# Second layer's transformer: feed-forward padded to 384 columns on chip, floor by a maximum over pairs, values of even slots projected in odd slots

## The chip, the cores and the metric

One core of one Trainium2 chip runs the whole kernel. The metric is the time of one execution on the device in microseconds, the median of several runs.

## What is computed

Four layers follow one another over 4 x 512 tokens of 128 features; each is `x = x + attention(norm(x)) * silu(ffn(norm(x)))`. The change touches only the "ffn" of the one with index 2, which is itself a transformer of six layers with 16 heads of 64 and a window of 32:

```python
qkv = shift_tokens(x) @ Wqkv                       # 128 -> 3 * 1024
q = l2norm(q) * qs ; k = l2norm(k) * ksc           # t / max(|t|, 1e-12), per head
q, k = rotary(q), rotary(k)                        # with position-dependent scale
attn = softmax(mask(q k^T * 8))                    # own block of 32 keys and the one before it
x1 = x + (attn @ v) @ Wo
h = layernorm(shift_tokens(x1)) * g + b
a, gate = split(h @ W1 + b1)                       # 128 -> 2 * 341
x = x1 + (a * gelu(gate)) @ W2 + b2                # 341 -> 128
```

In the code this stage is `t2`, the layer of index 2; the title counts its transformer as the second layer's.

## The kernel before

The stage is the function `transformer32`. The 2048 tokens are 16 tiles of 128 rows, and the 16 heads are two groups of 8, so one layer is 32 units of work (tile and group) and the six layers are 192. A unit is called G or n. All engines walk through the same list of slots; in slot s, four units are in work at once: `now` = s (scores, softmax, weighing), `turn` = s + 1 (queries and keys transposed), `mid` = s + 2 (keys rotated on GpSimd), `ahead` = s + 3 (projected, squared, summed, normalised, queries rotated). In even slots the head outputs of a tile are mixed (`tail`) and the feed-forward ends (`last`); in odd slots the sum and norm are turned and gate and up are computed (`ffn`). A pair of slots is one tile.

The order on each engine is written out by hand; engines meet through semaphores only, and each engine works its list strictly in order. One unit's q, k and v land in three PSUM banks `wa`; a bank is claimed again when the unit before it has been read (`claim`). All transposes share two banks `T` in turn (`turn_bank`).

TensorE (L1152 and below), in an odd slot: `score`, `project q`, `turn_sum`, `project k`, `turn_qk q`, `turn_p`, `project v`, `weigh`, `turn_qk k`, `turn_norm`, `turn_o`, `gate_up`. In an even slot: `score`, `project q`, `project k`, `turn_qk q`, `project v`, `turn_p`, `down`, `turn_qk k`, `weigh`, `mix_heads`, `turn_o`. Lines of the profile: project L1055, score L1070 and L1077, turn_p L1085, turn_qk L1093, weigh L1104, turn_o L1112, mix_heads L1123, turn_sum L1129, turn_norm L1133, gate_up L1142, down L1149.

ScalarE, in each slot: square of q (L1205), exponentials (L1213), square of k, copies of turned queries (L1232) and probabilities (L1229), logarithm and exponential for the reciprocal roots (L1217, L1219), copies of turned keys (L1237), the turned norm (L1226, odd), values (L1244), heads (L1240), and in odd slots a table load (L1247), three gelus (L1251) and a table load back (L1253).

VectorE: maximum and subtraction (L1345, L1347), gating (L1326), sums of squares (L1299), the floor of the sums (L1303, `tensor_scalar` with 1e-24), reciprocal and head outputs (L1370, L1372), normalisation of q and k (L1310). GpSimd: four operations for each rotation (L999 to L1001, L1010 or L1016) and one power (L1006).

SP's queue issues eight moves a unit (L957), which lay the values out for the window, after `v_in` of the unit and `weighed` of the unit two before. It also loads each layer's weights (L937 to L954). The feed-forward is 341 wide, in chunks of 128, 128 and 85 columns (`HC`).

Of the kernel before, what the change touches and what calls it, by code (L numbers as in the profile page):

```python
# [20 lines left out]
P = 128  # L21
# [758 lines left out]
def transformer32(nc, g, dram, name, depth, heads, hid, wqkv, qs, ks, wo, ln_g, ln_b, w1, b1, w2, b2):  # L780
# [31 lines left out]


    wa_job, T_job, T_list = {}, {}, []
    for even, now, turn, mid, ahead, tail, ffn, last in slots():
        for kind, n in (("q", ahead), ("k", ahead), ("v", ahead)):
            if n is not None:
                wa_job[kind, n] = len(wa_job)
        for kind, n in (("q", turn), ("p", now), ("k", turn), ("o", now), ("gate", ffn), ("up", ffn)):
            if n is not None:  # L820
                T_job[kind, n] = len(T_list)
                T_list.append((kind, n))

    with Stage(nc, name) as st:
        w_qkv = st.sb("w_qkv", [P, 2, 3 * INNER])
        w_o = st.sb("w_o", [P, 2, heads // 2, DIM])
        w_1 = st.sb("w_1", [P, 2, 2 * hid])
        w_2 = st.sb("w_2", [P, 2, NH, DIM])
# [13 lines left out]
        sq = st.sb("sq", [P, 2, 8, HD])  # L842
        ssq = st.sb("ssq", [P, 2, 16])
        logs = st.sb("logs", [P, 2, 16])
# [31 lines left out]
        c_in = st.sem("c_in")  # L876
        zeroed = st.sem("zeroed")
        resid_in = st.sem("resid_in")
        v_moved = [st.sem(f"v_moved{i}") for i in range(2)]
# [50 lines left out]
        with nc.Block() as block:  # L930
            @block.sync
            def _(sp):
                def load(l):
# [9 lines left out]
                    sp.dma_start(w_o[:, z, :, :], wo[l].rearrange("(c p) n -> p c n", p=P)).then_inc(sem, 16)  # L943
                    sp.dma_start(w_1[:, z, :], w1[l]).then_inc(sem, 16)
                    sp.dma_start(lng[:, z, :], ln_g[l:l + 1].rearrange("a p -> p a"), allow_slow_non_contiguous=True).then_inc(sem, 16)
# [10 lines left out]
                def move(dst, src, sem):  # L956
                    sp.dma_start(dst.rearrange("p j d -> p (j d)"), src).then_inc(sem, 16)  # L957

                load(0)
                sp.wait_ge(zeroed, 4)  # L960
                for G in range(TG):
# [57 lines left out]
            def _(pe):  # L1019
                def claim(kind, n):  # L1020

                    if n:
                        if kind == "v":
                            pe.wait_ge(v_in.sem, v_in.at(n - 1))
                        else:
                            pe.wait_ge(normed.sem, normed.at(n - 1, 1 if kind == "q" else 2))
                    return wa[:, wa_job[kind, n] % 3, :]

# [106 lines left out]
                def gate_up(t):  # L1135
                    l = layer_of(t)
                    pe.wait_ge(lnT_in.sem, lnT_in.at(t, 1))
                    for half, kind in ((1, "gate"), (0, "up")):
                        bank = turn_bank(kind, t)
                        for c, (at, size) in enumerate(HC):  # L1140
                            lo = half * hid + at
                            m = pe.matmul(bank[0:size, c * P:(c + 1) * P], w_1[:, l % 2, lo:lo + size], lnT[:, :], start=True, stop=True)  # L1142
                        m.then_inc(T_up.sem, 1)

                def down(t):
                    l = layer_of(t)
                    pe.wait_ge(h_in.sem, h_in.at(t, NH))
                    for c, (at, size) in enumerate(HC):
                        m = pe.matmul(fT, w_2[0:size, l % 2, c, :], hT[0:size, c, :], start=(c == 0), stop=(c == NH - 1))  # L1149
                    m.then_inc(f_up.sem, 1)  # L1150

                for even, now, turn, mid, ahead, tail, ffn, last in slots():  # L1152
# [42 lines left out]
            def _(act):  # L1195
                act.activation(resid[0:64, :, 0:SEQ], xnT[0:64, :].rearrange("p (b s) -> p b s", b=BATCH), ACT.Copy).then_inc(resid_in, 1)
                act.activation(resid[64:P, :, 1:SEQ + 1], xnT[64:P, :].rearrange("p (b s) -> p b s", b=BATCH), ACT.Copy).then_inc(resid_in, 1)
                act.wait_ge(zeroed, 4)

                def square(kind, n):  # L1200
                    r = 0 if kind == "q" else 1
                    act.wait_ge(wa_up.sem, wa_up.at(wa_job[kind, n]))
                    if n:
                        act.wait_ge(summed.sem, summed.at(n - 1, r + 1))
                    act.activation(sq[:, r].rearrange("p h d -> p (h d)"), wa[:, wa_job[kind, n] % 3, :], ACT.Square).then_inc(squared.sem, 1)  # L1205

# [8 lines left out]
                def roots(n):  # L1215
                    act.wait_ge(floored.sem, floored.at(n))
                    act.activation(logs[:, n % 2, :], ssq[:, n % 2, :], ACT.Ln, scale=LIFT).then_inc(logged.sem, 1)  # L1217
                    act.wait_ge(logged.sem, logged.at(n))
                    act.activation(inv[:, n % 2, :], logs[:, n % 2, :], ACT.Exp, scale=-0.5).then_inc(inved.sem, 1)  # L1219
# [22 lines left out]
                def copy_v(n):  # L1242
                    act.wait_ge(wa_up.sem, wa_up.at(wa_job["v", n]))
                    act.activation(vn[:, n % RV, :, :, 0:HD], wa[:, wa_job["v", n] % 3, :].rearrange("p (j r d) -> p r j d", j=4, r=2), ACT.Copy).then_inc(v_in.sem, 1)  # L1244

                def gelus(t):
                    act.preload_act_table_set("gelu_and_others")  # L1247
                    l = layer_of(t)
                    bank = turned("gate", t)
                    for c, (at, size) in enumerate(HC):  # L1250
                        act.activation(gg[0:size, c, :], bank[0:size, c * P:(c + 1) * P], ACT.Gelu,  # L1251
                                       bias=b_1[0:size, l % 2, 1, c:c + 1]).then_inc(gelu_in.sem, 1)
                    act.preload_act_table_set("natural_log_exp_and_others")  # L1253

                act.preload_act_table_set("natural_log_exp_and_others")
                for even, now, turn, mid, ahead, tail, ffn, last in slots():
# [22 lines left out]
                    if ffn is not None:  # L1279
                        gelus(ffn)  # L1280

            @block.vector
            def _(v):
                v.memset(resid[64:P, :, 0:1], 0.0).then_inc(resid_in, 1)
                v.wait_ge(c_in, 2 * 16)

# [9 lines left out]
                def sums(kind, n):  # L1296
                    r = 0 if kind == "q" else 1
                    v.wait_ge(squared.sem, squared.at(n, r + 1))
                    v.tensor_reduce(ssq[:, n % 2, 8 * r:8 * r + 8], sq[:, r], X, ALU.add).then_inc(summed.sem, 1)  # L1299

                def floor(n):
                    v.wait_ge(summed.sem, summed.at(n, 2))
                    v.tensor_scalar(ssq[:, n % 2, :], ssq[:, n % 2, :], 1e-24, None, ALU.max).then_inc(floored.sem, 1)  # L1303

                def normalise(kind, n):
                    r, read = (0, q_rot) if kind == "q" else (1, k_rot)
                    v.wait_ge(inved.sem, inved.at(n))
                    if n:
                        v.wait_ge(read.sem, read.at(n - 1, 3))
                    v.scalar_tensor_tensor(out=qn[:, r], in0=spread(inv[:, n % 2, 8 * r:8 * r + 8], 2, HD), scalar=LIFT ** 0.5,  # L1310
                                           in1=wa[:, wa_job[kind, n] % 3, :].rearrange("p (h d) -> p h d", h=8),
                                           op0=ALU.mult, op1=ALU.mult).then_inc(normed.sem, 1)
# [8 lines left out]
                def gated(t):  # L1321
                    l, j = layer_of(t), T_job["up", t]
                    v.wait_ge(T_up.sem, T_up.at(j))
                    for c, (at, size) in enumerate(HC):
                        v.wait_ge(gelu_in.sem, gelu_in.at(t, c + 1))
                        v.scalar_tensor_tensor(out=hT[0:size, c, :], in0=T[0:size, j % 2, c * P:(c + 1) * P], scalar=b_1[0:size, l % 2, 0, c:c + 1],  # L1326
                                               in1=gg[0:size, c, :], op0=ALU.add, op1=ALU.mult).then_inc(h_in.sem, 1)

# [2548 lines left out]
```

## Time and profile before

| | us |
|---|---|
| median of 3 runs | 3893.35 |
| lowest, highest | 3887.17, 3898.36 |
| the profiled execution's own time | 3903.03 |
| its span, first to last instruction | 3901.3 |
| from the first instruction of this stage to the next stage, about | 1457 to 3260 |

A timeline row gives start, duration, engine, line, operation, what it writes and reads, and the count of merged instructions; in brackets stands how long the engine was idle before it and what ended that. Durations of neighbouring instructions overlap somewhat, since the engines are pipelined; what counts is the distance from start to start. PE is TensorE's products, PEld its weight loads, DVE is VectorE, ACT ScalarE, POOL GpSimd, SPq the queue of SyncE.

### The profile page before, as it was taken

To read this page: it belongs to the slowest core of one execution; us is meant where nothing else is said; L and a number is where in the kernel's file an instruction comes from. 1 tells how busy PE (TensorE), PEld (TensorE's weight loads), DVE (VectorE), ACT (ScalarE), POOL (GpSimd) and SP (SyncE) were. 2 spreads that over 40 slices of the span, in tenths; PEclk is the share of its full clock that TensorE was granted. 3 is DMA by queue.
4 is the path that set the end of the run, shared out by engine and by line. 5 is a ranking of instruction groups with operands and counts; after the bars stand their busy time and mean duration, and the time that the engine had idled before them with its cause. 6 is when DMAs were issued, how large, how long until landed. Compare 5 with 4: busy or idle time off the path is not lost. (4 is left out here: it accounts for less than half of the span.)

```text
span 3901.3 us, 124853 instructions
## 1 busy us (share of the span) xinstructions
PE 3535.7 (91%) x52653; PEld 2416.1 (62%) x52653; DVE 2444.6 (63%) x5150; ACT 2288.7 (59%) x4664; POOL 2084.5 (53%) x2227
## 2 busy tenths in 40 slices
PE   7996999998999988999999999999999996968885
PEld 4664555544566655766676666676676775846664
DVE  4446445512566646777777777677677775568885
ACT  2233555522455555766776676676676775457775
POOL 2003000000121128888888888888888884177773
PEclk9997999999899999999999999999999997989997
DMA  1000000010000003112112211211211111121010
GB/s 27 2 3 24 1 1 1 1 31 7 1 2 2 2 18 85 48 49 70 47 48 60 58 48 46 73 47 45 72 48 46 47 48 25 31 79 24 21 24 20
DMA packets 155562, 130.09 MB, mean 33 GB/s; under 512 B 53592, under 2 KB 144768, under 8 KB 154112
## 3 DMA queue, kind: packets, MB, share of 16 engines
q1 hardware_dynamic: 155008, 122.09, 12.0%
q8 instruction: 422, 6.91, 0.8%
q14 instruction: 132, 1.08, 0.1%
HBM read 31.93 MB, written 3.54 MB: 9 GB/s over the span
## 5 line engine op out<-in xcount | busy, mean ns | idle before, releaser
L1055 PE MATMUL t_wa<-t_w_qkv,t_resid 128*128 128x512 f32 x1152 | 606.6, 627 | 16.2 <-DMA t_scales<-in_L_ffn_k_scale 11.8
L999 POOL TENSOR_TENSOR t_ra<-t_qn,t_rot 128x512 f32<-128x512 f32 x384 | 490.1, 1276 | 179.3 <-DVE t_qn L1310 175.4
L1205 ACT ACTIVATE t_sq<-t_wa 128x512 f32<-128x512 f32 x384 | 227.6, 593 | 172.8 <-PE t_wa L1055 171.7
L3037 DVE TENSOR_REDUCE a_nmax<-a_A 128x2 f32<-128x1024 f32 (+3 forms) x256 | 206.1, 823 | 126.9 <-PE a_A L2935 124.6
L1345 DVE TENSOR_REDUCE t_nmax<-t_S 128x8 f32<-128x512 f32 x192 | 132.8, 692 | 238.1 <-PE t_S L1077 232.7
L1000 POOL TENSOR_TENSOR t_rb<-t_qn,t_rot 128x256 f32<-128x256 f32 x384 | 279.8, 729 | 0.0
L1001 POOL TENSOR_TENSOR t_rb<-t_qn,t_rot 128x256 f32<-128x256 f32 x384 | 279.6, 728 | 0.0
L3030 POOL TENSOR_SCALAR_AFFINE_SELECT a_pt<-a_pt 128x512 f32<-128x512 f32 x128 | 79.7, 634 | 371.9 <-ACT a_pt L3010 371.9
L1299 DVE TENSOR_REDUCE t_ssq<-t_sq 128x8 f32<-128x512 f32 x384 | 261.1, 683 | 17.9 <-ACT t_sq L1205 12.7
L1310 DVE SCALAR_TENSOR_TENSOR t_qn<-t_inv,t_wa 128x512 f32<-128x512 f32 x384 | 249.7, 680 | 13.0 <-POOL t_rb L1001 5.7
L1055 PEld LDWEIGHTS t_wa<-t_w_qkv,t_resid 128*128 128x128 f32 x1152 | 186.7, 195 | 113.9 <-issue 88.2
L1093 PEld LDWEIGHTS t_T<-ident,t_ra 128*128 128x128 f32 x1536 | 185.1, 143 | 115.7 <-issue 104.3
L1016 POOL TENSOR_TENSOR t_ra<-t_ra,t_rb 128x512 f32<-128x512 f32 x192 | 246.0, 1281 | 15.0
L1010 POOL TENSOR_TENSOR t_ra<-t_ra,t_rb 128x512 f32<-128x512 f32 x192 | 244.0, 1271 | 15.1
L3010 ACT ACTIVATE a_pt<-a_B 128x512 f32<-128x512 f32 (+1 forms) x384 | 176.5, 528 | 118.6 <-PE a_B L2946 118.6
L1093 PE MATMUL t_T<-ident,t_ra 128*128 128x128 f32 x1536 | 240.1, 279 | 0.7 <-ACT t_gg L1251 0.5
L2455 POOL COPY a_rep<-a_rden 128x512 f32<-128x512 f32 x32 | 19.6, 613 | 390.9 <-DVE a_rden L2484 390.9
L1123 PE MATMUL t_misc<-t_oT,t_w_o 128*128 128x128 f32 x1536 | 198.9, 283 | 0.9 <-DVE t_resid L1334 0.9
L1104 PEld LDWEIGHTS t_S<-t_vw,t_pT 64*32 64x32 f32 x9216 | 132.4, 106 | 91.9 <-issue 91.7
L1077 PE MATMUL t_S<-t_kT,t_qT 64*32 64x64 f32 x12288 | 169.5, 223 | 20.4 <-issue 20.4
L1123 PEld LDWEIGHTS t_misc<-t_oT,t_w_o 128*128 128x128 f32 x1536 | 180.6, 193 | 10.3 <-issue 1.4
L2946 PE MATMUL a_B<-a_Q,a_K 32*128 32x384 f32 (+3 forms) x1024 | 183.0, 453 | 1.0 <-ACT a_pt L3010 0.6
(498 smaller groups left out, 9340.0 us busy)
## 6 DMA issues: line engine op xcount, KB each, us to landing
t_vw<-t_vn SPq DMA_DIRECT2D x768, 66.0 KB
t_vw<-t_vn SPq DMA_DIRECT2D x672, 33.0 KB
t_w_qkv<-in_L_ffn_Wqkv SPq DMA_DIRECT2D x6, 1536.0 KB, 6.6
t_v<-t_vn SPq DMA_DIRECT2D x56, 132.0 KB, 2.8
t_vw<-t_nothing SPq DMA_DIRECT2D x96, 33.0 KB
t_w_o<-in_L_ffn_Wo SPq DMA_DIRECT2D x6, 512.0 KB
f_h<-t_L_ffn_h_w SPq DMA_DIRECT2D x2, 1024.0 KB, 7.5
t_w<-in_L_ffn_W SPq DMA_DIRECT2D x6, 341.0 KB
```

Source lines behind the costliest of these rows:

```text
L999: pool.tensor_tensor(ra[:, n % 2, r], qn[:, r], spread(cos, 1, 8), ALU.mult).then_inc(done.sem, 1)
L1000: pool.tensor_tensor(rb[:, n % 2, r, :, 0:32], qn[:, r, :, 32:64], spread(sin[:, 0:32], 1, 8), ALU.mult).then_inc(done.sem, 1)
L1001: pool.tensor_tensor(rb[:, n % 2, r, :, 32:64], qn[:, r, :, 0:32], spread(sin[:, 32:64], 1, 8), ALU.mult).then_inc(done.sem, 1)
L1010: pool.tensor_tensor(ra[:, mid % 2, 1], ra[:, mid % 2, 1], rb[:, mid % 2, 1], ALU.add).then_inc(k_roped.sem, 1)
L1016: pool.tensor_tensor(ra[:, ahead % 2, 0], ra[:, ahead % 2, 0], rb[:, ahead % 2, 0], ALU.add).then_inc(q_roped.sem, 1)
L1055: pe.matmul(bank, resid[:, b, lo:lo + P], w_qkv[:, l % 2, at:at + 512], start=True, stop=True).then_inc(wa_up.sem, 1)
L1093: m = pe.transpose(bank[:, j * P:(j + 1) * P], ra[:, n % 2, r, 2 * j:2 * j + 2, :].rearrange("p h d -> p (h d)"), ident[:, :])
L1123: m = pe.matmul(yT, w_o[:, l % 2, c, :], oT[:, c // 4, c % 4, :], start=(c == 0), stop=(c == 4 * NG - 1))
L1205: act.activation(sq[:, r].rearrange("p h d -> p (h d)"), wa[:, wa_job[kind, n] % 3, :], ACT.Square).then_inc(squared.sem, 1)
L1299: v.tensor_reduce(ssq[:, n % 2, 8 * r:8 * r + 8], sq[:, r], X, ALU.add).then_inc(summed.sem, 1)
L1310: v.scalar_tensor_tensor(out=qn[:, r], in0=spread(inv[:, n % 2, 8 * r:8 * r + 8], 2, HD), scalar=LIFT ** 0.5, in1=wa[:, wa_job[kind, n] % ...
L3037: v.tensor_reduce(nmax[:, u % 2, t, :].rearrange("p (j e) -> p j e", e=32)[:, 2 * pair:2 * pair + 2, 0], A[:, 2 * pair:2 * pair + 2, 0:(t ...
```

## The change

Three things are altered in `transformer32`, and nothing elsewhere.

The feed-forward is computed as three full chunks of 128. `w_1` gets room for 384 columns for each half, `w_2` and `b_1` are used to their full 128 rows; the padding is set to zero by three memsets of GpSimd ahead of its others. The first loads of weights wait until all seven memsets are done.

The floor writes into a tile of its own: the sums of squares stand in `ssq[..., 0]`, the constant 1e-24 in `ssq[..., 1]`, and a `tensor_reduce` with maximum over the last axis takes the place of the `tensor_scalar`.

The values of the unit that an even slot projected (`ahead` there) are projected in the odd slot behind it, where the same unit is `mid`, ahead of `weigh`. The odd slot's own values (`ahead`) are projected after `turn_norm`, ahead of `turn_o`. On ScalarE the first copy stands ahead of `roots`, the second behind `copy_o` and ahead of the gelus.

```diff
+    def values(even, mid, ahead):
+        return [] if even else [n for n in (mid, ahead) if n is not None]
...
-        w_1 = st.sb("w_1", [P, 2, 2 * hid])
+        w_1 = st.sb("w_1", [P, 2, 2, NH * P])
...
-        ssq = st.sb("ssq", [P, 2, 16])
+        ssq = st.sb("ssq", [P, 2, 16, 2])
+        floor_ssq = st.sb("floor_ssq", [P, 2, 16])
...
+                sp.wait_ge(zeroed, 7)
                 load(0)
-                sp.wait_ge(zeroed, 4)
...
+                pool.memset(w_1[:, :, :, hid:NH * P], 0.0).then_inc(zeroed, 1)
+                pool.memset(w_2[:, :, NH - 1, :], 0.0).then_inc(zeroed, 1)
+                pool.memset(b_1[:, :, :, NH - 1], 0.0).then_inc(zeroed, 1)
                 pool.memset(vn[:, :, :, :, :], 1.0).then_inc(zeroed, 1)
...
-                        for c, (at, size) in enumerate(HC):
-                            lo = half * hid + at
-                            m = pe.matmul(bank[0:size, c * P:(c + 1) * P], w_1[:, l % 2, lo:lo + size], lnT[:, :], start=True, stop=True)
+                        for c in range(NH):
+                            m = pe.matmul(bank[:, c * P:(c + 1) * P], w_1[:, l % 2, half, c * P:(c + 1) * P], lnT[:, :], start=True, stop=True)
...
                     if even:
-                        if ahead is not None:
-                            project("v", ahead)
                         if now is not None:
                             turn_p(now)
...
                         if now is not None:
                             turn_p(now)
-                        if ahead is not None:
-                            project("v", ahead)
+                        if mid is not None:
+                            project("v", mid)
                         if now is not None:
                             weigh(now)
...
                         if ffn is not None:
                             turn_norm(ffn)
+                        if ahead is not None:
+                            project("v", ahead)
                         if now is not None:
                             turn_o(now)
...
+                    if not even and mid is not None:
+                        copy_v(mid)
                     if ahead is not None:
                         roots(ahead)
...
-                    if ahead is not None:
-                        copy_v(ahead)
                     if now is not None:
                         copy_o(now)
+                    if not even and ahead is not None:
+                        copy_v(ahead)
                     if ffn is not None:
                         gelus(ffn)
...
+                v.memset(ssq[:, :, :, 1], 1e-24).then_inc(limits, 1)
+                v.wait_ge(limits, 1)
...
-                    v.tensor_scalar(ssq[:, n % 2, :], ssq[:, n % 2, :], 1e-24, None, ALU.max).then_inc(floored.sem, 1)
+                    v.tensor_reduce(floor_ssq[:, n % 2, :], ssq[:, n % 2, :, :], X, ALU.max).then_inc(floored.sem, 1)
```

`down`, the gelus and the gating lose their `0:size` limits in the same way.

## Rows read from the trace of the kernel before

**Rows 1.** The page, part 1: busy time, share of the span, instructions.
```profile
PE 3535.7 (91%) x52653; PEld 2416.1 (62%) x52653; DVE 2444.6 (63%) x5150; ACT 2288.7 (59%) x4664; POOL 2084.5 (53%) x2227
```

**Rows 2.** Stretches, one pair: length, PE, PEld, DVE, ACT, POOL busy, clock, DMA share, GB/s.
```profile
2525.50:2543.60 18.10, 17.73 (x354) 12.69 (x353) 13.38 (x30) 13.05 (x26) 16.12 (x18) 1.00 0.19 48
```

**Rows 3.** Timeline of ScalarE, end of an odd slot and start of the even one.
```profile
2529.81 0.60 ACT L1237 ACTIVATE t_kT<-t_T 128x512 f32<-128x512 f32 x1 [0.80 <-PE t_T L1093]
2530.31 0.45 ACT L1226 ACTIVATE t_lnT<-t_misc,t_lnb,t_lng 128x128 f32<-128x128 f32 x1
2530.65 0.60 ACT L1244 ACTIVATE t_vn<-t_wa 128x512 f32<-128x512 f32 x1
2531.13 0.61 ACT L1240 ACTIVATE t_oT<-t_T 128x512 f32<-128x512 f32 x1
2531.75 1.28 ACT L1247 ACT_TABLE_LOAD   x1
...
2535.73 0.62 ACT L1213 ACTIVATE t_p<-t_p 128x512 f32<-128x512 f32 x1
```

**Rows 4.** Timeline of TensorE's products, the same pair.
```profile
2525.49 0.27 PE L1129 MATMUL t_misc<-ident,t_resid 128*128 128x128 f32 x1
2525.60 1.02 PE L1055 MATMUL t_wa<-t_w_qkv,t_resid 128*128 128x512 f32 x2
2526.46 0.60 PE L1093 MATMUL t_T<-ident,t_ra 128*128 128x128 f32 x4
...
2529.61 0.27 PE L1133 MATMUL t_misc<-ident,t_ln 128*128 128x128 f32 x1
...
2530.22 0.66 PE L1112 MATMUL t_T<-ident,t_o 128*128 128x128 f32 x4 [0.33 <-DVE t_o L1372]
...
2535.80 1.02 PE L1055 MATMUL t_wa<-t_w_qkv,t_resid 128*128 128x512 f32 x2
2536.66 0.60 PE L1085 MATMUL t_T<-ident,t_p 128*128 128x128 f32 x4
...
2539.09 2.05 PE L1123 MATMUL t_misc<-t_oT,t_w_o 128*128 128x128 f32 x16
2541.09 0.65 PE L1112 MATMUL t_T<-ident,t_o 128*128 128x128 f32 x4
```

**Rows 5.** VectorE's floor by its line (ns min/median/max), and VectorE and GpSimd around one.
```profile
L1303 DVE TENSOR_SCALAR t_ssq<-t_ssq x192: 174/396/1316, 1471.0 to 3242.8; 128x16 f32<-128x16 f32 x192
...
2539.45 0.61 DVE L1303 TENSOR_SCALAR t_ssq<-t_ssq 128x16 f32<-128x16 f32 x1
...
2540.34 0.69 DVE L1372 TENSOR_TENSOR t_o<-t_S,t_rden 128x512 f32<-128x512 f32 x1
...
2538.77 1.26 POOL L1010 TENSOR_TENSOR t_ra<-t_ra,t_rb 128x512 f32<-128x512 f32 x1
```

**Rows 6.** Groups by line and shape: busy us, mean ns of one, idle before.
```profile
L1142 PEld LDWEIGHTS t_T<-t_lnT,t_w 128*128 128x128 f32 x728 | 94.9, 190 | 34.9 <-ACT t_oT L1240 24.1 <-ACT t_lnT L1226 10.5
...
L1142 PEld LDWEIGHTS t_T<-t_lnT,t_w 128*85 128x85 f32 x364 | 48.2, 155 | 0.0
```

**Rows 7.** Timelines at the start of the stage: SP's queue, GpSimd, TensorE.
```profile
1457.13 0.33 SPq L937 DMA_DIRECT2D t_w_qkv<-in_L_ffn_Wqkv  x1
...
1459.81 0.33 POOL L988 MEMSET t_nothing<- 128x264 f32 x1
...
1463.73 0.11 POOL L990 MEMSET t_resid<- 128x4 f32 x1
...
1465.92 4.51 PE L1055 MATMUL t_wa<-t_w_qkv,t_resid 128*128 128x512 f32 x6 [11.81 <-DMA t_scales<-in_L_ffn_k_scale]
```

**Rows 8.** TensorE's waits and clock: a first slot, its stretch, a key projection after a long hole.
```profile
1493.29 0.66 PE L1112 MATMUL t_T<-ident,t_o 128*128 128x128 f32 x4 [1.03 <-DVE t_o L1372]
...
1485.00:1500.00 15.00, 12.79 (x309) 7.80 (x310) 10.07 (x17) 8.76 (x19) 14.69 (x16) 1.00 0.11 28
...
2452.16 1.91 PE L1055 MATMUL t_wa<-t_w_qkv,t_resid 128*128 128x512 f32 x2
```

More of the change, by code:

```diff
@@ L811, in slots @@
             yield s % 2 == 0, group(s), group(s + 1), group(s + 2), group(s + 3), part(s, 0), part(s, 1), part(s, 2)
+    def values(even, mid, ahead):
+        return [] if even else [n for n in (mid, ahead) if n is not None]
     wa_job, T_job, T_list = {}, {}, []
     for even, now, turn, mid, ahead, tail, ffn, last in slots():
-        for kind, n in (("q", ahead), ("k", ahead), ("v", ahead)):
+        for kind, n in [("q", ahead), ("k", ahead)] + [("v", n) for n in values(even, mid, ahead)]:
             if n is not None:
@@ L822, in transformer32 @@
                 T_list.append((kind, n))
+    WA = {"q": 0, "k": 1, "v": 2}
     with Stage(nc, name) as st:
@@ L877, in transformer32 @@
         zeroed = st.sem("zeroed")
+        limits = st.sem("limits")
         resid_in = st.sem("resid_in")
@@ L943, in load @@
                     sp.dma_start(w_o[:, z, :, :], wo[l].rearrange("(c p) n -> p c n", p=P)).then_inc(sem, 16)
-                    sp.dma_start(w_1[:, z, :], w1[l]).then_inc(sem, 16)
+                    sp.dma_start(w_1[:, z, :, 0:hid], w1[l].rearrange("p (h n) -> p h n", h=2)).then_inc(sem, 16)
                     sp.dma_start(lng[:, z, :], ln_g[l:l + 1].rearrange("a p -> p a"), allow_slow_non_contiguous=True).then_inc(sem, 16)
@@ L1026, in claim @@
                             pe.wait_ge(normed.sem, normed.at(n - 1, 1 if kind == "q" else 2))
-                    return wa[:, wa_job[kind, n] % 3, :]
+                    return wa[:, WA[kind], :]
                 def turn_bank(kind, n):
@@ L1147, in down @@
                     pe.wait_ge(h_in.sem, h_in.at(t, NH))
-                    for c, (at, size) in enumerate(HC):
-                        m = pe.matmul(fT, w_2[0:size, l % 2, c, :], hT[0:size, c, :], start=(c == 0), stop=(c == NH - 1))
+                    for c in range(NH):
+                        m = pe.matmul(fT, w_2[:, l % 2, c, :], hT[:, c, :], start=(c == 0), stop=(c == NH - 1))
                     m.then_inc(f_up.sem, 1)
@@ L1197, in _ @@
                 act.activation(resid[64:P, :, 1:SEQ + 1], xnT[64:P, :].rearrange("p (b s) -> p b s", b=BATCH), ACT.Copy).then_inc(resid_in, 1)
-                act.wait_ge(zeroed, 4)
+                act.wait_ge(zeroed, 7)
                 def square(kind, n):
@@ L1204, in square @@
                         act.wait_ge(summed.sem, summed.at(n - 1, r + 1))
-                    act.activation(sq[:, r].rearrange("p h d -> p (h d)"), wa[:, wa_job[kind, n] % 3, :], ACT.Square).then_inc(squared.sem, 1)
+                    act.activation(sq[:, r].rearrange("p h d -> p (h d)"), wa[:, WA[kind], :], ACT.Square).then_inc(squared.sem, 1)
                 def turned(kind, n):
@@ L1216, in roots @@
                     act.wait_ge(floored.sem, floored.at(n))
-                    act.activation(logs[:, n % 2, :], ssq[:, n % 2, :], ACT.Ln, scale=LIFT).then_inc(logged.sem, 1)
+                    act.activation(logs[:, n % 2, :], floor_ssq[:, n % 2, :], ACT.Ln, scale=LIFT).then_inc(logged.sem, 1)
                     act.wait_ge(logged.sem, logged.at(n))
@@ L1243, in copy_v @@
                     act.wait_ge(wa_up.sem, wa_up.at(wa_job["v", n]))
-                    act.activation(vn[:, n % RV, :, :, 0:HD], wa[:, wa_job["v", n] % 3, :].rearrange("p (j r d) -> p r j d", j=4, r=2), ACT.Copy).then_inc(v_in.sem, 1)
+                    act.activation(vn[:, n % RV, :, :, 0:HD], wa[:, WA["v"], :].rearrange("p (j r d) -> p r j d", j=4, r=2), ACT.Copy).then_inc(v_in.sem, 1)
                 def gelus(t):
@@ L1249, in gelus @@
                     bank = turned("gate", t)
-                    for c, (at, size) in enumerate(HC):
-                        act.activation(gg[0:size, c, :], bank[0:size, c * P:(c + 1) * P], ACT.Gelu,
-                                       bias=b_1[0:size, l % 2, 1, c:c + 1]).then_inc(gelu_in.sem, 1)
+                    for c in range(NH):
+                        act.activation(gg[:, c, :], bank[:, c * P:(c + 1) * P], ACT.Gelu, bias=b_1[:, l % 2, 1, c:c + 1]).then_inc(gelu_in.sem, 1)
                     act.preload_act_table_set("natural_log_exp_and_others")
@@ L1298, in sums @@
                     v.wait_ge(squared.sem, squared.at(n, r + 1))
-                    v.tensor_reduce(ssq[:, n % 2, 8 * r:8 * r + 8], sq[:, r], X, ALU.add).then_inc(summed.sem, 1)
+                    v.tensor_reduce(ssq[:, n % 2, 8 * r:8 * r + 8, 0], sq[:, r], X, ALU.add).then_inc(summed.sem, 1)
                 def floor(n):
                     v.wait_ge(summed.sem, summed.at(n, 2))
-                    v.tensor_scalar(ssq[:, n % 2, :], ssq[:, n % 2, :], 1e-24, None, ALU.max).then_inc(floored.sem, 1)
+                    v.tensor_reduce(floor_ssq[:, n % 2, :], ssq[:, n % 2, :, :], X, ALU.max).then_inc(floored.sem, 1)
                 def normalise(kind, n):
@@ L1310, in normalise @@
                     v.scalar_tensor_tensor(out=qn[:, r], in0=spread(inv[:, n % 2, 8 * r:8 * r + 8], 2, HD), scalar=LIFT ** 0.5,
-                                           in1=wa[:, wa_job[kind, n] % 3, :].rearrange("p (h d) -> p h d", h=8),
+                                           in1=wa[:, WA[kind], :].rearrange("p (h d) -> p h d", h=8),
                                            op0=ALU.mult, op1=ALU.mult).then_inc(normed.sem, 1)
@@ L1323, in gated @@
                     v.wait_ge(T_up.sem, T_up.at(j))
-                    for c, (at, size) in enumerate(HC):
+                    for c in range(NH):
                         v.wait_ge(gelu_in.sem, gelu_in.at(t, c + 1))
-                        v.scalar_tensor_tensor(out=hT[0:size, c, :], in0=T[0:size, j % 2, c * P:(c + 1) * P], scalar=b_1[0:size, l % 2, 0, c:c + 1],
-                                               in1=gg[0:size, c, :], op0=ALU.add, op1=ALU.mult).then_inc(h_in.sem, 1)
+                        v.scalar_tensor_tensor(out=hT[:, c, :], in0=T[:, j % 2, c * P:(c + 1) * P], scalar=b_1[:, l % 2, 0, c:c + 1],
+                                               in1=gg[:, c, :], op0=ALU.add, op1=ALU.mult).then_inc(h_in.sem, 1)
                 def add_ffn(t):
```

## The prediction

> **What bounds the kernel now.** I read the page first, then the transformer of the second layer in stretches, then three timelines of one pair of slots. The page says TensorE is busy 91% of the span [rows 1], but a busy share names no chain. The stretch view shows a very regular loop: one pair of slots, cut from one turn of the sum to the next, takes 18.1 us at full clock, with TensorE busy 17.73 and ScalarE only 13.05 [rows 2]. There are 96 such pairs (192 slots). So the question is what closes the loop of one pair.
>
> ScalarE's timeline from the odd slot into the even one answers half of it [rows 3]. From the copy of the turned keys at 2529.81 every instruction begins where the one ahead lets go: keys, norm, values (2530.65), heads (`copy_o`, 2531.13), table load (2531.75), the gelus, a second table load, the square, and the exponentials of the even slot, which end at 2535.73 + 0.62 = 2536.35. Only the first row shows idle time, 0.80, ended by TensorE. ScalarE is 72% busy and still sets this half: from the first table load to the end of the exponentials it is 4.60 us of back-to-back work.
>
> TensorE's timeline gives the other half [rows 4]. `turn_p` of the even slot starts at 2536.66, 0.31 after the exponentials end, since the value projection (2535.80, two passes of 0.43) is ahead of it in the queue and fills the wait. From there TensorE has no hole: ffn down, keys, weighing, mixing (2539.09 to 2541.14), `turn_o` at 2541.09, and on to the odd slot. So the loop is: even `turn_p`, TensorE without a pause to the odd slot's `turn_p`; weighing, keys turned, then ScalarE's chain to the even exponentials.
>
> **The change, part by part.**
>
> 1. **The odd slot gets a second value projection (`ahead`)**, after `turn_norm` and before `turn_o`. `turn_norm` starts at 2529.61; a projection queued behind one 128-column turn starts 0.11 later (2525.49 to 2525.60), and what follows it 0.86 after its start (2525.60 to 2526.46) [rows 4]. So it starts at 2529.72 and `turn_o` at 2530.58, against 2530.22 now, where the queue sat idle 0.33 for `t_o`: of 0.86 us, 0.36 is not covered. The copy of the heads starts 0.69 after `turn_o` where ScalarE waits for it (estimate from `turn_o` 0.66 long plus the gap seen before the keys): 2531.27. That is only 0.14 later than now.
>
> 2. **ScalarE's order changes: heads, then values, then table load.** Today the values' copy sits between norm and heads and fills the time in which `turn_o` is awaited. Moved behind, it fills nothing: norm's copy lets go at 2530.65, ScalarE idles to 2531.27, the heads take 0.48 (the step 2530.65 to 2531.13), the values 0.60 plus 0.02, and the table load starts at 2532.37 instead of 2531.75 [rows 3]. I take +0.60. Everything back to back behind it shifts with it, and the even exponentials end at 2536.95.
>
> 3. **The even slot loses its projection.** `turn_p` then starts about 0.06 after the exponentials instead of 0.31, at 2537.01 against 2536.66. A gain of 0.25 out of the 0.86 us removed; the rest was time in which TensorE would have waited for the exponentials anyway. Net for the half from odd to even: 0.60 - 0.25 = **+0.35 us**.
>
> 4. **The odd slot's first projection (`mid`)** takes the place of the one there now, ahead of weighing, and its copy goes into ScalarE's 0.80 us hole before the keys (a copy costs 0.48) [rows 3]. Nothing. The copy missing in the even slot was in a wait too: nothing gained. Its moves on SP's queue start when both the values and the weighing two slots back are there; the values of odd groups now come in that same slot, about when weighing ends, so SP is not later.
>
> 5. **The floor.** The operation takes 174 ns at best and 1316 at worst; at 2539.45 it takes 0.61 and ends at 2540.06, just as GpSimd's addition (2538.77 + 1.26 = 2540.03) ends [rows 5]. It waits for GpSimd. With the reduction (0.2 us, by the 174 ns of the same row as nearest) about 0.4 us goes from the even slot. But what follows it, reciprocal and `t_o`, ends at 2541.03, while mixing holds `turn_o` until 2541.14 [rows 4, 5]. So it's hidden: nothing. The Trainium skill (SBUF — State Buffer, "SBUF: two separate sides") says that VectorE and GpSimd lock a shared pair of ports for a whole instruction, and that a `tensor_scalar` in a two-port mode takes part in that. The trace agrees (0.61 against 0.174). By that rule alone, 0.4 us in each pair would make 38 us faster; the row of `turn_o` says that mixing stands in front of it. Only in the first slots, which have nothing to weigh, is the floor on the chain: between 0 and 1.14 us in each of three slots, I take -1.0 in all (bounds 0 and -3.4).
>
> 6. **Padding.** Loads of 85 columns become 128: 155 to 190 ns, 35 ns for each of four per pair [rows 6], in a stretch (gate and up) that ends long before the exponentials need it: at most 0.14 us of score time, hidden under ScalarE's chain. If that cover went, 96 x 0.14 = 13 us. Products, gelus and gatings last alike at 85 and 128 partitions.
>
> 7. **The stage's start.** `load(0)` now stands behind `zeroed`, which takes all of GpSimd's memsets. Today the first load is issued at 1457.13 and TensorE starts at 1465.92, after 11.81 us of waiting for it; the memsets end at 1463.84 [rows 7]. The new ones (172, 256 and 4 elements) cost about 0.7 together (264 elements: 0.33; 4: 0.11). The load goes out at about 1464.5: **+7.4 us**, nothing hides it, since every engine of the stage waits for it (bounds 6.7 and 8).
>
> **Sum.** 96 x 0.35 = 33.6; + 7.4; - 1.0 = +40.0 us. The profiled execution took 3903.03 (span 3901.3), so it would take 3943. The median is 9.7 below the profiled time: 3893.35 + 40.0 = **3933.4**. Bounds of the pair: if `turn_o` came no later, the heads' copy would start at about 2530.91 and the table load 0.26 later than now, net +0.01; if `turn_p` kept its lag of 0.31, +0.60. With the start: +3 to +65 us, 3897 to 3959.
>
> **Rivals.**
> - **Near +0.01 a pair: about the same.** The projection fits fully into the hole before `turn_o`, or the heads' copy starts without delay. For it: the hole is there, 0.33. Against: it's under half of 0.86. Time: 3893.35 + 1 + 6.4 = 3901. Chance 0.14.
> - **Faster: TensorE's queue sets the even `turn_p`, not ScalarE.** Then the 0.86 taken from the even slot counts whole, and 0.36 comes back in the odd one: -0.50 x 96 + 6.4 = -42, 3852. It decides if the exponentials could end before 2535.80, where the value projection starts now. For it: TensorE's busy 17.73 of 18.1. Against: ScalarE's rows have no gap from 2529.81 on. Chance 0.09.
> - **Slower still: the clock.** In the even slot TensorE now waits about 1 us for the exponentials in each pair. A wait of 1.03 us stands in the first slots, in a stretch at granted clock 1.00, so the full 2.4 GHz survived it; after the long hole at a weight load the key projection took 1.91 [rows 8] instead of 1.02 [rows 4], as at the lower level. If one projection of each pair ran so: 96 x 0.89 = +85 on top, 4019. The Trainium skill (TensorE: Matmul & The Clock Gate, "A second HAM failure mode: psum-queue depth-cycling") says that small repeated holes can make the clock swing; nothing in this loop shows it, and the busy share changes by only 0.3 of 18 us. Chance 0.04.
>
> **How the numbers follow.** Forecast 0.73; rivals 0.14, 0.09, 0.04. Range: 3897 to 3955, from the near rival's time to just under the upper bound. A measurement of this kernel can tell 0.3%, 11.7 us, from no change: faster 0.09, same 0.14, slower 0.77.
>
> **What would show it.** The pair's period 18.4 to 18.5 instead of 18.1; the table load preceded by the values instead of the heads; ScalarE idle about 0.6 before the heads' copy; TensorE idle about 1 us before the even `turn_p`; the floor near 0.2 everywhere; first projection of the stage some 7 us later. Wrong if the period stays at 18.1 (then `turn_o` was not delayed), or falls below it (then the exponentials were not ScalarE's to set).

## Result and profile after

The changed kernel takes 3930.16 us at the median of four runs (3918.77 to 3933.10), the kernel before 3890.86 at the median of its four; the ratio is 1.0093, with a 95% interval of 1.0066 to 1.012. Forecast were 3933.4 us, and slower than before.

The profiled execution took 3933.1 (span 3931.4), 30.1 us more of span than before. That divides as follows, by the starts of the same instructions in both traces:

| part of the span | before | after | difference |
|---|---|---|---|
| up to the stage's first instruction | 1457.1 | 1458.3 | +1.2 |
| from there to the first projection | 8.8 | 16.2 | +7.4 |
| first projection to the last `turn_sum` | 1815.8 | 1831.6 | +15.8 |
| from there to the end of the program | 619.6 | 625.3 | +5.7 |

The first and last lines lie outside what the change does; the last one took 618 to 628 us in the profiles of all kernels below, the new floor or not (618.3 with it, 618.1 without), so I read it as spread between executions. The third line is less than 95 periods at the median would give (+20): at the five changes of layer and where the next weights are loaded some 20 pairs are longer than the rest. All that the loop had over 95 median pairs was 56 us before and 52 after (43 to 57 in the kernels below).

The second line first: SP's queue, GpSimd and TensorE at the stage's start, as [rows 7].

```profile
1458.29 0.25 POOL L996 MEMSET t_w<- 128x172 f32 x1 [20.21 <-POOLq L61]
1458.46 0.33 POOL L997 MEMSET t_w<- 128x256 f32 x1
1458.72 0.11 POOL L998 MEMSET t_b<- 128x4 f32 x1
...
1465.36 0.11 POOL L1002 MEMSET t_resid<- 128x4 f32 x1
...
1465.50 0.33 SPq L946 DMA_DIRECT2D t_w_qkv<-in_L_ffn_Wqkv  x1
...
1474.48 5.46 PE L1067 MATMUL t_wa<-t_w_qkv,t_resid 128*128 128x512 f32 x6 [19.25 <-DMA t_scales<-in_L_ffn_k_scale]
```

The load leaves at 1465.50, right behind the last memset, and TensorE has waited 19.25 us for it instead of 11.81.

Now the loop. One pair of slots by the stretch view (columns as [rows 2]), from one `turn_sum` (2523.08) to the next (2541.33):

```profile
2523.10:2541.30 18.20, 17.24 (x353) 12.63 (x352) 12.75 (x30) 13.08 (x26) 16.03 (x18) 1.00 0.19 47
```

TensorE's clock is still granted in full, and it is busy 17.24 us where it was 17.73. ScalarE from the odd slot into the even one, as [rows 3]:

```profile
2527.39 0.60 ACT L1248 ACTIVATE t_kT<-t_T 128x512 f32<-128x512 f32 x1 [0.32 <-PE t_T L1105]
2527.89 0.45 ACT L1237 ACTIVATE t_lnT<-t_misc,t_lnb,t_lng 128x128 f32<-128x128 f32 x1
2528.80 0.60 ACT L1251 ACTIVATE t_oT<-t_T 128x512 f32<-128x512 f32 x1 [0.46 <-PE t_T L1124]
2529.29 0.60 ACT L1255 ACTIVATE t_vn<-t_wa 128x512 f32<-128x512 f32 x1
2529.91 1.28 ACT L1258 ACT_TABLE_LOAD   x1
...
2533.89 0.62 ACT L1224 ACTIVATE t_p<-t_p 128x512 f32<-128x512 f32 x1
```

ScalarE idles 0.46 us for the heads, copies them, then the values, and the table load comes 2.52 us after the keys' copy instead of 1.94. From there to the end of the exponentials (2534.51) it is 4.60 us as before. TensorE in the same pair, as [rows 4]:

```profile
2527.19 0.27 PE L1145 MATMUL t_misc<-ident,t_ln 128*128 128x128 f32 x1
2527.30 1.02 PE L1067 MATMUL t_wa<-t_w_qkv,t_resid 128*128 128x512 f32 x2
2528.16 0.60 PE L1124 MATMUL t_T<-ident,t_o 128*128 128x128 f32 x4
...
2534.57 0.66 PE L1097 MATMUL t_T<-ident,t_p 128*128 128x128 f32 x4 [0.94 <-ACT t_p L1224]
...
2537.05 2.05 PE L1135 MATMUL t_misc<-t_oT,t_w_o 128*128 128x128 f32 x16
2538.94 0.60 PE L1124 MATMUL t_T<-ident,t_o 128*128 128x128 f32 x4
```

The projection starts 0.11 after the norm's turn and pushes `turn_o` to 0.86 after its own start; the even slot's `turn_p` has waited 0.94 for the exponentials and starts 0.06 behind them. Mixing starts at 2537.05 and the even slot's `turn_o` 1.89 later. The floor, by its line (before: [rows 5]), no longer depends on GpSimd (ns min/median/max):

```profile
L1317 DVE TENSOR_REDUCE t_floor_ssq<-t_ssq x192: 185/186/189, 1479.6 to 3267.3; 128x16 f32<-128x32 f32 x192
```

### The profile page after: what moved, and what is told of

Its sections match the earlier page's. It is cut to its first block and busy times, and to the rows that moved or that the text cites. A ratio compares the mean times of both kernels' runs of the same rounds, so it can differ in the third digit from the quotient of the medians.

```text
span 3931.4 us, 124847 instructions
## 1 busy us (share of the span) xinstructions
PE 3516.1 (89%) x52643; PEld 2424.6 (62%) x52653; DVE 2387.8 (61%) x5151; ACT 2286.5 (58%) x4664; POOL 2087.2 (53%) x2230
## 5 line engine op out<-in xcount | busy, mean ns | idle before, releaser
L1097 PE MATMUL t_T<-ident,t_p 128*128 128x128 f32 x768 | 125.2, 286 | 90.3 <-ACT t_p L1224 88.8
L1251 ACT ACTIVATE t_oT<-t_T 128x512 f32<-128x512 f32 x192 | 114.8, 598 | 145.3 <-PE t_T L1124 145.2
```

## Experiments

For all kernels I took the same distances out of the trace, each the median over 92 to 95 pairs. "Period" is from one `turn_sum` to the next. "Odd half" is from the odd slot's `turn_p` to the even slot's, "even half" from there to the next odd one. "Load" is from the keys' copy to the table load on ScalarE, "start" from the stage's first instruction to its first projection. Medians of parts need not add up to that of the whole. The kernel before ran beside each group of kernels on the same chip: 3892.86 us, 3893.12 and 3895.07 at the median. Ratios are to it; the changed kernel's is to the 3890.86 of its own group. A difference between kernels of different groups has the spread of both groups in it.

| kernel | time | ratio (95%) | period | odd half | even half | load | start |
|---|---|---|---|---|---|---|---|
| before | 3890.86 | | 18.03 | 9.85 | 8.16 | 1.94 | 8.8 |
| changed | 3930.16 | 1.0093 (1.0066 to 1.012) | 18.25 | 10.07 | 8.17 | 2.51 | 16.2 |
| floor_alone | 3889.55 | 0.9989 (0.9979 to 0.9998) | 17.95 | 9.77 | 8.12 | 1.94 | 8.7 |
| values_alone | 3916.99 | 1.0058 (1.0042 to 1.0073) | 18.24 | 10.07 | 8.17 | 2.51 | 8.6 |
| early_load | 3922.46 | 1.0069 (1.0054 to 1.0083) | 18.25 | 10.07 | 8.17 | 2.51 | 9.1 |
| values_before_heads | 3887.51 | 0.9981 (0.9970 to 0.9992) | 17.82 | 9.63 | 8.17 | 2.07 | 16.0 |
| copy_in_even | 3880.05 | 0.9963 (0.9951 to 0.9975) | 17.76 | 9.59 | 8.17 | 2.02 | 16.1 |
| heads_first | 3930.53 | 1.0096 (1.0074 to 1.0118) | 18.31 | 10.14 | 8.17 | 2.57 | 15.8 |
| no_pad_copy_first | 3881.34 | 0.9970 (0.9957 to 0.9982) | 17.81 | 9.62 | 8.17 | 2.07 | 9.1 |
| down_first | 3882.27 | 0.9970 (0.9959 to 0.9982) | 17.88 | 9.99 | 7.85 | 2.07 | 8.8 |
| even_copy_no_pad | 3875.57 | 0.9955 (0.9940 to 0.9970) | 17.76 | 9.57 | 8.17 | 2.02 | 8.7 |
| best_all | 3866.27 | 0.9931 (0.9916 to 0.9946) | 17.69 | 9.52 | 8.14 | 1.71 | 8.6 |
| best_old_floor | 3897.08 | 1.0005 (0.9995 to 1.0014) | 18.06 | 9.55 | 8.49 | 1.71 | 8.5 |

### The parts of the change, one by one

**floor_alone.**

```diff
-                    v.tensor_scalar(ssq[:, n % 2, :], ssq[:, n % 2, :], 1e-24, None, ALU.max).then_inc(floored.sem, 1)
+                    v.tensor_reduce(floor_ssq[:, n % 2, :], ssq[:, n % 2, :, :], X, ALU.max).then_inc(floored.sem, 1)
```

> The kernel before with the maximum over pairs as its floor and nothing else of the change. The theory of the prediction (mixing hides the even slot's floor): no measurable change, 0 to -3 us, period of a pair of slots as before, 18.03 us at the median. The rival (the floor's wait for GpSimd is on the path in a part of the pairs, where the odd slot's head outputs come late): the odd half, from the odd slot's transposition of probabilities to the even slot's, falls from a median of 9.85 us to the undisturbed 9.74, the period to about 17.95, and the kernel gains 8 to 12 us.

The rival has it in the loop: the odd half falls from 9.85 to 9.77 and the period to 17.95. The time doesn't follow in full: it falls by 3 to 4 us (0.11%, interval 0.02 to 0.21%), where 96 x 0.09 = 8.6 and the rival's 8 to 12 were expected. Where the rest stays is not shown.

**values_alone.** The kernel before with the parts of the change in `values`, TensorE's list and ScalarE's list.

> The kernel before with the moved value projections and copies alone. Theory: the table load comes 0.57 us later after the keys' copy, 0.26 us comes back as the even slot's transposition no longer waits behind a projection; +0.31 us a pair less what floors in the way already cost, so +0.25 to +0.35 us a pair and +24 to +33 us in all, and more than the whole change's loop costs (+0.21 a pair). The rival (the moved projections cost as little as the whole loop's difference and the floor brings nothing): +0.21 a pair, +20 us.

The table load is 0.57 later, as the theory has it, but the period rises by 0.21, the rival's figure, and is that of the whole change (18.24 and 18.25). The time rises by 24 us (interval 16 to 28), which fits either. So in the new schedule the new floor and the padding together change nothing in the loop: this kernel has neither. VectorE and GpSimd at an even slot's floor:

```profile
2526.57 1.27 POOL L1017 TENSOR_TENSOR t_ra<-t_ra,t_rb 128x512 f32<-128x512 f32 x1
...
2527.90 0.17 DVE L1312 TENSOR_SCALAR t_ssq<-t_ssq 128x16 f32<-128x16 f32 x1
2528.10 0.21 DVE L1379 RECIPROCAL t_rden<-t_S 128x8 f32<-128x8 f32 x1
```

GpSimd's addition has ended (2527.84) when the floor begins, so it takes 0.17; it does so in 92 of 94 even slots. The odd slots' floors take 1.12 at the median here, behind GpSimd, and nothing waits for them: `turn_o` stands behind the projection and starts 0.77 after the keys' copy, as in the changed kernel.

**early_load.**

```diff
+                sp.wait_ge(zeroed, 3)
+                load(0)
                 sp.wait_ge(zeroed, 7)
-                load(0)
```

> The changed kernel, but the first loads wait only for the three memsets of the padding instead of all seven. Theory: the 7.4 us at the stage's start are that wait; the first projection comes 6.8 to 7.2 us sooner after the stage's first instruction, the time falls by about 7 us against the changed kernel (3923 where that has 3930), the loop's period stays 18.25. Rival (the loads weren't what the stage's start waits for, or other work takes the place): 0 to -2 us.

```profile
1455.98 0.33 SPq L946 DMA_DIRECT2D t_w_qkv<-in_L_ffn_Wqkv  x1
...
1464.57 5.46 PE L1068 MATMUL t_wa<-t_w_qkv,t_resid 128*128 128x512 f32 x6 [12.19 <-DMA t_scales<-in_L_ffn_k_scale]
```

The load leaves with the third memset, SP's queue and TensorE as shown, and TensorE waits 12.19 us. The start is 7.1 us shorter and the time 7.7 lower than the changed kernel's, at an unchanged period. The theory holds; the two were timed in different groups, so the 7.7 has the spread of both behind it and the 7.1 of the trace is the better figure.

### What sets the odd half

**values_before_heads.** ScalarE's list:

```diff
+                    if not even and ahead is not None:
+                        copy_v(ahead)
                     if now is not None:
                         copy_o(now)
-                    if not even and ahead is not None:
-                        copy_v(ahead)
```

> The changed kernel, but the odd slot's second copy of values stands ahead of the copy of the heads again, as before the change; projections stay where the change put them. Theory (ScalarE's order is the larger term): the copy fits into the 0.46 us in which ScalarE waits for the turned heads, the table load comes 0.40 to 0.46 us sooner, the period falls from 18.25 to 17.80 to 17.85 and the kernel to about 3888 to 3892, level with the kernel before or a little faster. Rival (the projection ahead of the turned heads is what costs, whatever ScalarE's order): the period stays within 0.1 of 18.25 and the time within 10 us of the changed kernel's.

```profile
2520.03 0.60 ACT L1248 ACTIVATE t_kT<-t_T 128x512 f32<-128x512 f32 x1 [0.32 <-PE t_T L1105]
2520.53 0.45 ACT L1237 ACTIVATE t_lnT<-t_misc,t_lnb,t_lng 128x128 f32<-128x128 f32 x1
2521.00 0.60 ACT L1255 ACTIVATE t_vn<-t_wa 128x512 f32<-128x512 f32 x1
2521.50 0.59 ACT L1251 ACTIVATE t_oT<-t_T 128x512 f32<-128x512 f32 x1
2522.11 1.28 ACT L1258 ACT_TABLE_LOAD   x1
```

ScalarE has no hole of 0.46 any more: the values' copy stands in it, the table load comes 2.08 after the keys, the period falls by 0.43, and the time to 3887.5, just under the theory's 3888 to 3892. With this one swap the new placement of the projections is a little faster than the kernel before, late loads included. The order on ScalarE cost all the loop's loss.

**copy_in_even.**

```diff
-                    if not even and mid is not None:
+                    if mid is not None:
                         copy_v(mid)
...
-                    if not even and ahead is not None:
-                        copy_v(ahead)
```

> The changed kernel, but the values that the odd slot projects last are copied in the even slot behind, in ScalarE's wait ahead of the reciprocal roots, so that no values' copy stands between the keys' copy and the table load. Theory (the loop runs through ScalarE's back-to-back work): the table load comes 2.03 us after the keys' copy (2.51 in the changed kernel), the period is 17.75 to 17.80, the time about 3885 to 3890. Rival (TensorE's queue sets the loop and moving a copy doesn't help): 18.25 and 3930.

The load distance is 2.02 and the period 17.76, the theory's figures; the time, 3880, is 5 us below its 3885 to 3890, and far from the rival's 3930. TensorE's list is that of the changed kernel to the letter, so the order of its queue is not what set the loop there.

**heads_first.** In the odd slot `project("v", ahead)` stands behind `turn_o`.

> The changed kernel with the odd slot's second value projection behind the turned heads instead of ahead of them. The heads are turned 0.37 us sooner (0.40 us after the keys' copy starts instead of 0.77), but the values then land at about 1.9 us, and the table load waits for their copy: 2.50 to 2.55 us as in the changed kernel. Theory (the end of the values' copy sets the table load): period 18.25 within 0.05, time as the changed kernel's. Rival (the delay of the turned heads costs by itself): the period falls by 0.14 to 0.37, to 17.9 to 18.1.

`turn_o` is sooner (0.40 after the keys' copy starts instead of 0.77), and the table load is not: 2.57. ScalarE as before it:

```profile
2526.68 0.60 ACT L1248 ACTIVATE t_kT<-t_T 128x512 f32<-128x512 f32 x1 [0.32 <-PE t_T L1105]
...
2527.78 0.60 ACT L1251 ACTIVATE t_oT<-t_T 128x512 f32<-128x512 f32 x1
2528.64 0.60 ACT L1255 ACTIVATE t_vn<-t_wa 128x512 f32<-128x512 f32 x1 [0.26 <-PE t_wa L1067]
2529.26 1.28 ACT L1258 ACT_TABLE_LOAD   x1
```

Now it is the projection that ScalarE waits for (0.26 at the values' copy). The period is 18.31, 0.01 above the range that I gave, and on the theory's side: the delay of `turn_o` alone does not make the loss, the end of the last copy ahead of the table load does.

### Towards a faster kernel

**no_pad_copy_first.** The kernel before with the moved projections, the new floor and ScalarE's order of values_before_heads; 341 columns and loads at once.

> The kernel before with the moved projections and the new floor, without the padding and its late loads, and with the values' copy ahead of the heads' copy. Theory: padding costs nothing in the loop (period 17.82, as with the padding), and the stage's first projection comes 8.7 us after the stage's first instruction instead of 16.1, so the time is 7 to 8 us below the same schedule with padding (3887.5): about 3880, 0.3% below the kernel before. Rival (the padded loads and products cost too): the period falls as well, to 17.7, and the time to 3868 or so.

Period 17.81 against 17.82 with the padding, 3881.3 against 3887.5. The difference of 6.2 us is about the start's (16.0 to 9.1), though the two were timed in different groups. The theory holds: padding is free in the loop, and all that these runs show of its cost is the wait in front of the loads.

**down_first.** In even slots `down(last)` stands ahead of `turn_p(now)`.

> The kernel of no_pad_copy_first, and in even slots the feed-forward's last product stands ahead of the turned probabilities, in the 0.5 to 0.6 us in which TensorE waits for the exponentials. Theory: TensorE's 0.67 us there leave the stretch in which it has no pause, but weighing then waits for the copy of the probabilities, so 0.1 to 0.25 us of period is gained: 17.6 to 17.7 and about 3865 to 3872. Rival (what is gained ahead is lost behind in the wait for the copy): period 17.8 to 17.9, time 3880 or more.

```profile
2527.33 0.60 PE L1102 MATMUL t_T<-ident,t_ra 128*128 128x128 f32 x4
2527.86 0.94 PE L1158 MATMUL t_misc<-t_hT,t_w 128*128 128x128 f32 x6
2528.63 0.60 PE L1094 MATMUL t_T<-ident,t_p 128*128 128x128 f32 x4
2529.44 0.63 PE L1102 MATMUL t_T<-ident,t_ra 128*128 128x128 f32 x4 [0.21 <-ACT t_qT L1241]
```

My theory fell here and the rival holds, in period and time. The even half is 0.32 shorter (7.85), but the odd half is 0.37 longer, since `turn_p` starts behind the product, 0.42 after the exponentials instead of 0.05, and 0.21 of a new hole appears before the keys' turn, which waits for ScalarE's copy of the queries to free its bank. The period is 17.88, 0.07 more than without it.

**even_copy_no_pad.** The schedule of copy_in_even without padding and late loads.

> The schedule of copy_in_even without the padding and its late loads. Theory: the loop as there (period 17.76), the stage's first projection 8.7 to 9.1 us after the stage's first instruction instead of 16.1: 7 us less than copy_in_even, about 3873. Rival: the same 3880, if the late start was made good later.

The period is the same, 17.76, and the start 7.4 us shorter in the trace: the theory's. The time is 3875.6, 4.5 us less than copy_in_even in another group and 2.6 above the forecast, so it leans to the theory without deciding how much of the start is kept.

**best_all.** The order of copy_in_even on ScalarE and of heads_first on TensorE, without padding (its difference from the kernel before, in part):

```diff
                         if now is not None:
                             turn_o(now)
+                        if ahead is not None:
+                            project("v", ahead)
                         if ffn is not None:
                             gate_up(ffn)
...
+                    if mid is not None:
+                        copy_v(mid)
                     if ahead is not None:
                         roots(ahead)
```

> The kernel of even_copy_no_pad with the odd slot's second value projection behind the turned heads. Its copy is made in the even slot, so nothing of ScalarE waits for it before the table load. Theory (heads_first kept its period only because the table load waited for the values' copy): the table load comes 1.71 us after the keys' copy instead of 2.02, the period falls by about 0.3 to 17.45 to 17.5, the time to about 3843 to 3848, 1.2% below the kernel before. Rival (TensorE has no pause left in that half: the scores come so late that the subtraction or the queries' turn holds the even slot instead): the table load is sooner but the lag from the exponentials to the turned probabilities or the time from table load to exponentials grows by as much; period 17.7 or more, 3865 to 3873.

It is the fastest, 3866.3 us, 0.69% below the kernel before (0.54 to 0.84%) and 1.6% below the changed one. The table load is sooner by 0.31 as the theory says, but only 0.07 of that arrives in the period. TensorE in the even slot, and VectorE and ScalarE beside it:

```profile
2508.99 0.60 PE L1102 MATMUL t_T<-ident,t_ra 128*128 128x128 f32 x4
2509.61 0.63 PE L1094 MATMUL t_T<-ident,t_p 128*128 128x128 f32 x4
...
2508.61 0.85 DVE L1337 SCALAR_TENSOR_TENSOR t_hT<-t_T,t_b,t_gg 128x128 f32<-128x128 f32 x3
2508.82 0.62 ACT L1222 ACTIVATE t_p<-t_p 128x512 f32<-128x512 f32 x1
```

The scores start 1.47 after the table load instead of 0.90, behind the projection, and subtraction, gating and the turned queries come later with them. Of the 0.31, 0.06 goes between the table load and the exponentials, and 0.13 between their end and `turn_p` (0.18 instead of 0.05, medians). At that place three things end together: the exponentials at 2509.44; gating at 2509.46, which frees the bank that `turn_p` writes (`turn_bank`); and the queries' turn, behind which TensorE is free some 0.53 after 2508.99 (the step from such a turn to the next instruction in down_first), at 2509.52. `turn_p` starts at 2509.61. In 70 even slots from the middle of the stage the trace shows it waiting for gating in 32, by 0.14, and for no other instruction's end in 38. So no single one of them holds it alone. The rival is right on the period (17.69, near its 17.7) and its time of 3865 to 3873; the theory's 3843 to 3848 is missed by 18 us.

**best_old_floor.** best_all with the floor of the kernel before.

> As best_all, but with the floor of the kernel before (tensor_scalar). If the floor matters once the loop is shorter: period longer by 0.1 to 0.3 us and 10 to 25 us slower than best_all. If mixing and other waits hide it, as the changed kernel and values_alone suggest (periods 18.25 and 18.24): the period within 0.03 and the time within 4 us of best_all.

Here the floor is worth 0.37 us a pair and 31 us in all, more than in the case that I had written down. The even half grows from 8.14 to 8.49. VectorE, GpSimd and TensorE at one floor:

```profile
2513.59 0.83 DVE L1310 TENSOR_SCALAR t_ssq<-t_ssq 128x16 f32<-128x16 f32 x1
...
2514.70 0.69 DVE L1379 TENSOR_TENSOR t_o<-t_S,t_rden 128x512 f32<-128x512 f32 x1
...
2513.13 1.27 POOL L1017 TENSOR_TENSOR t_ra<-t_ra,t_rb 128x512 f32<-128x512 f32 x1
...
2513.23 2.05 PE L1130 MATMUL t_misc<-t_oT,t_w_o 128*128 128x128 f32 x16
2515.45 0.66 PE L1119 MATMUL t_T<-ident,t_o 128*128 128x128 f32 x4 [0.17 <-DVE t_o L1379]
```

The floor lasts 0.83 us until GpSimd's addition ends (2514.40), `t_o` ends at 2515.39, and `turn_o` starts 2.22 after mixing began. With the new floor that distance is 1.89. Late floors are the rule here: in 83 of 94 even slots, with 0.79 as the median.

## Why the prediction was right, and where not

**The time and the sign** were right, and so was the mechanism of the moved values. The floor was not, and part of the close hit is luck. Point by point:

1. **`turn_o` pushed back by 0.36** (step 1). The trace shows the projection 0.11 after the norm's turn and `turn_o` 0.86 after the projection; against the keys' copy it moved from 0.40 to 0.77. Right.
2. **Table load +0.60** (step 2). Measured +0.57 (1.94 to 2.51). Right, and values_before_heads shows that the order on ScalarE is the cause: swapped back, 0.44 of it goes. That the moved copy "fills nothing" was the term that decided the sign.
3. **`turn_p` gains 0.25** (step 3). The lag behind the exponentials went from 0.31 at the median to 0.05. Right.
4. **First projection, SP's queue: nothing** (step 4). The keys' copy still waits for TensorE (0.32 instead of 0.80), and weighing shows no wait for the moves in either trace. Right.
5. **The floor: hidden, nothing** (step 5). Wrong. The step read that mixing holds `turn_o` until 2541.14, the drawn end of its last product. But in the changed trace `turn_o` starts 1.89 us after mixing begins, before the drawn end, and in the pair that was walked through [rows 4] it is 2.00. So what held it there was `t_o`, made 0.11 late by the floor. In the kernel before, that distance is 1.95 or more in 28 of 95 even slots; in floor_alone it is so in none. The floor also made `turn_o` of the odd slot late, in 32 pairs; in floor_alone in 2. The two kernels differ in nothing but the floor, so together this is the 0.09 us a pair by which floor_alone's period is shorter. In the new schedule there is nothing of this to gain, since the even slot's old floor falls where GpSimd is idle (values_alone). So the change takes the 0.09 away, but by the schedule; with it the new floor is worth nothing.
6. **Padding: hidden** (step 6). Right: values_before_heads and no_pad_copy_first, alike but for the padding and the loads' wait, have periods of 17.82 and 17.81.
7. **The start: +7.4** (step 7). Measured +7.4 in the trace. early_load takes 7.1 of it away. Right.
8. **The first slots: -1.0** (step 5). Not seen as the floor's. From the first projection to the first `turn_sum` it is 46.9 us before, 46.5 after, 46.7 in floor_alone and 46.3 in values_alone, which has the old floor; `turn_o` of the very first slot waits 1.03 in all of them.

**The sum.** The net of +0.35 a pair was too large: the period rose by 0.21. Its two terms measured 0.57 - 0.26 = 0.31, which is also the difference of the odd halves where no floor stands in the way (9.77 in floor_alone, 9.76 in the walked pair, 10.07 after). The other 0.09 is the old floor's wait, which was in the loop before and is gone after; the sum had it at nothing. 96 x 0.21 = 20 us, and with 7.4 from the start 28; the profiled span shows 23 from the stage's first instruction to the last `turn_sum`. The sum had 40.0, and the timed medians differ by 39.3, with an interval of 26 to 47; against the 3892.9 to 3895.1 of the kernel before in later groups it is 35 to 37. The single parts give 24 (values_alone) and 7.7 (early_load against the changed kernel), together 32. So the traces account for some 28 of the 39 us and the rest is not located: the hit within 3.3 us of the median is partly luck, since the pair's net was 0.14 too large.

Two slips in the sum changed nothing: its terms give +4 and not +3 at the low end, and the stated range begins at that bound, 3897, not at the near rival's 3901.

**The rivals.** "About the same" needed a `turn_o` without delay; it was delayed by what was said. "TensorE's queue sets `turn_p`" is refuted by copy_in_even, which changes nothing on TensorE and takes 0.49 us off the period. "The clock": it stayed at 1.00 in the pair, with a wait of 0.94 us in each, and was 0.98 before and 0.99 after over the whole loop. The Trainium skill's rule on small repeated holes (TensorE: Matmul & The Clock Gate, "A second HAM failure mode: psum-queue depth-cycling") had no bearing in this loop.

## What to carry to other kernels

Where two engines hand a loop to and fro, a unit of work is free only in the hole in which the other engine is awaited: moved by one place, over an instruction that waits, the same copy cost 0.43 us of each pair. Check both lists, since filling TensorE's hole before `turn_o` made a hole of the same kind on ScalarE. Cost a change on the median over all repetitions, not on one walked through (a pair can be undisturbed in one half and disturbed in the other, as this one was), and read who holds an instruction from the distance of starts in undisturbed repetitions, not from drawn ends. And clearing buffers must not stand in front of the first loads: with the whole wait they cost 7.4 us once, for padding that needs 0.7.

## What the runs showed of the hardware

A `tensor_scalar` of 16 columns from SBUF to SBUF takes 0.174 us, or until 0.03 after GpSimd's running instruction ends (up to 1.32 in all). A `tensor_reduce` with the same effect takes 0.185 to 0.189 in 192 of 192 cases, with GpSimd as busy: in floor_alone it starts under a running GpSimd instruction in 81 of 93 even slots. The Trainium skill (SBUF — State Buffer, "SBUF: two separate sides") says that a VectorE instruction in a two-port mode and one of GpSimd take a shared pair of ports for the whole instruction. Both agree with it, if the `tensor_scalar` is in such a mode and the reduction in none.

What this wait costs depends on where the schedule puts the floor against GpSimd's list. Of the even slots' old floors, before `t_o`, these are the medians: 0.17 us in values_alone (2 of 94 over 0.25), 0.46 in the kernel before (76 of 93), 0.79 in best_old_floor (83 of 94). The new floor in their place shortens the period by nothing (18.24 against the changed kernel's 18.25), 0.09 and 0.37 us.
